# Two transformer layers on eight cores: norm roots by logarithm and exponential, last head pairs in a written-out order, experts begun by halves

## The chip, the cores and the metric

One Trainium2 chip, all 8 cores. Each core computes the whole network for its own batch element of 512 tokens by 128 features; no core talks to another. The time is that of the slowest core, in device microseconds (us).

## The reference

```python
x = L0_attn_x                                      # (8, 512, 128)
x = x + layernorm(attn0(layernorm(x)))             # 16 heads of 8, window 128, plus a latent branch and a gate
x = x + layernorm(ternary_mlp(layernorm(x)))       # 128 -> 512 -> 128, weights in {-1, 0, 1}
x = x + layernorm(attn1(layernorm(x)))             # 16 heads of 64, causal, q/k rms-norm and rope
x = x + layernorm(moe(layernorm(x)))               # 8 experts, top 2

def layernorm(x):  return (x - mean(x)) / sqrt(var(x) + 1e-5)

def moe(x):
    probs = softmax(x @ gate_w.T)                  # (tokens, 8)
    topw, sel = top_k(probs, 2); topw /= topw.sum(-1)
    gu = einsum('th,efh->etf', x, gate_up_w)       # 2 x 512 columns an expert
    hact = gu[..., 512:] * gelu(gu[..., :512])
    return einsum('eth,te->th', einsum('etf,ehf->eth', hact, down_w), combine(topw, sel))
```

There are eight norms: norm 0 ahead of the first attention, then two around each join (1 and 2, 3 and 4, 5 and 6), and norm 7 at the end.

## The kernel before

All five engines run streams written out by hand, tied by semaphores; the order of the calls in each stream is the order of execution. Tokens lie in T = 4 tiles of 128. Products that need more than bf16 are split: a value is a high bf16 part and a low bf16 part (the remainder), and three products high x high, high x low and low x high are summed in PSUM.

**Norms.** `layer_norm_stats` on VectorE makes mean and variance. For norms 1 to 4 ScalarE takes the square root (`root`) and VectorE the reciprocal; for norms 0, 5, 6 and 7 VectorE adds epsilon and GpSimd raises to the power -0.5 (`inverse_root`). In GpSimd's stream the root of norm 0 stands ahead of the memset of `v0` (128 x 2048). `add_block` normalises a branch and adds it to x, `norm_rows` normalises x, `take_means` corrects x afterwards. `keep_clock_up` issues matmuls whose result nobody reads, so that TensorE isn't idle: 20 at the head, 32 behind the second attention, 5 ahead of the router.

**Second attention.** Heads go in 8 pairs p. For a pair there are projections (`project`), turned q and k (`turn_part`), row scores for the maxima (`rows1`, units 0 to 2, read by VectorE's `unit_max`), turned maxima (`turn_max1`, ScalarE's `copy_max1`), column scores (`columns`, parts 0 to 2), two exponents a part on ScalarE (`exponents`: bf16, then fp32 in PSUM), the low part of the weights on VectorE (`low_weights`), and the values (`values1`, for each head of the pair, 30 products), which `attention_rows` on VectorE divides by the row sums. A loop over s skews the pairs: at step s it has the columns of pair s, the rows of s + 1, and the values of s - 2. The output projection goes by chunks of one pair: `turn_chunk(k)` transposes into bank 6, ScalarE copies (`take_chunk`), `output(k)` adds eight fp32 matmuls into bank 7. `OUT_AT` says after which part of which step TensorE does the next chunk, `TAKE_AT` where ScalarE copies it; the values of pairs 6 and 7 come in steps 8 and 9, and chunks 6 and 7 behind them. Beside this GpSimd makes the low parts of the experts' weights (`split_chunk`), for which SP loads fp32 chunks in two slots.

**Experts.** Norm 6's result is transposed into bank 7; ScalarE copies it twice over 512 columns (`xmT` in fp32, `xh` high in bf16), VectorE makes the low part, TensorE the router's logits from `xmT`. Then 64 half steps k of 256 tokens: `up(k)` has 12 products in one of `RING` = 6 banks; ScalarE's Gelu, VectorE's `product(k)`; every second k ScalarE's `high_h1(n)` and GpSimd's low part; `down(n)` runs `LAG` = 7 half steps behind (12 products of 128 columns). VectorE does the router's steps after the products in `ROUTER`, and `combine(e)` adds each expert with its weight. The exponential of the router's softmax is taken ahead of the first Gelu, with one change of ScalarE's table between them.

## Time and profile before

| | us |
|---|---|
| median of 3 runs | 312.56 |
| lowest and highest of them | 300.61, 313.07 |
| profiled execution | 300.79 |
| its span on the slowest core (core 1) | 298.9 |
| spans of the cores | 295.5 to 298.9 |

On core 1 the second attention's pairs run from about 100 to 214.5 us, the norms between it and the experts to 221.5, the experts to 291, the last norm and the stores to the end. In timelines the columns are: start in us, length in us, engine (PE is TensorE's matmuls, PEld its weight loads, DVE VectorE, ACT ScalarE, POOL GpSimd, SP the engine that issues most DMAs), line, operation with output and inputs, count; in brackets how long the engine had been idle and what released it.

### The profile page before, as it was taken

The page shows a single profiled execution, that of the slowest core. Times are in us where ns is not written, and L with a number is a line of the kernel's source. Part 1 is how long each engine was busy: PE and PEld are TensorE (multiplying, and loading weights), DVE is VectorE, ACT ScalarE, POOL GpSimd, SP SyncE. Part 2 cuts the span into 40 slices and gives each one's busy share as a digit, 9 for nine tenths or more (in the row PEclk, how much of TensorE's full clock was granted, in tenths as well). Part 3 has the DMA queues.
Part 4 walks back from the last instruction along what each step waited for, and adds up shares of the span by engine and source line. Part 5 has one row for each costly group of instructions (what it writes and reads, how often), then busy time and mean ns, then how long its engine had stood idle before and what let it go on. Part 6 is the DMA issues. An engine that isn't in the chain of part 4 may idle for free.

```text
span 298.9 us, 6958 instructions; the slowest of 8 cores (295.5 to 298.9 us)
## 1 busy us (share of the span) xinstructions
PE 259.7 (87%) x2767; PEld 190.6 (64%) x2767; DVE 201.8 (68%) x476; ACT 173.0 (58%) x323; POOL 155.3 (52%) x144
## 2 busy tenths in 40 slices
PE   8799988997674878989999988998899899999970
PEld 3345656573332866667777766777548799999960
DVE  3766395358568478999999997446266855555545
ACT  1376954472341575998978974655117466666640
POOL 1535039920000399988897862567013465665551
PEclk9999999999979597999999997999999999999996
DMA  7999500063000220001210200454000000000001
GB/s 154 254 212 202 117 2 0 3 69 73 0 2 0 56 85 3 0 28 47 71 48 26 73 2 0 143 154 131 2 0 1 2 4 0 2 2 3 0 2 35
DMA packets 7040, 15.04 MB, mean 50 GB/s; under 512 B 1984, under 2 KB 4192, under 8 KB 6624
## 3 DMA queue, kind: packets, MB, share of 16 engines
q1 hardware_dynamic: 6288, 11.08, 12.9%
q0 software_dynamic: 288, 3.15, 6.8%
q10 hardware_dynamic: 432, 0.37, 0.8%
q8 instruction: 22, 0.36, 0.5%
q14 instruction: 10, 0.08, 0.1%
HBM read 17.48 MB, written 0.26 MB: 59 GB/s over the span
## 4 chain that ended last, share of the span: by engine, by line
PE 45%; DVE 30%; ACT 10%; issue 8%; POOL 4%; DMA 1%; POOLq 0%; DVEq 0%; ACTq 0%
PE ps L719 40%; DVE mxw L1478 5%; DVE region L1486 5%; DVE bst L1210 2%; DVE ve L1462 2%; DVE gu_b L1454 2%; DMA x<-in_x 1%; ACT ps L649 1%; DVE region L1466 1%; POOL region L469 1%; DVE vmem L1470 1%; DVE x L1244 1%; ACT region L648 1%; POOL rstd L353 1%; PE ps L730 1%
## 5 line engine op out<-in xcount | busy, mean ns | idle before, releaser
L719 PE MATMUL ps<-region 128*128 128x256 bf16 (+7 forms) x428 | 53.4, 290 | 4.4 <-DVE mxw L1478 2.2
L469 POOL TENSOR_TENSOR region<-stage,region 128x512 bf16<-128x512 f32 x32 | 36.9, 1158 | 32.1 <-ACT region L704 32.0
L719 PE MATMUL ps<-masks_b,ident_b 128*128 128x128 bf16 (+2 forms) x265 | 47.6, 290 | 1.6 <-DVE mxb L1288 0.7
L719 PE MATMUL ps<-xh,gu_b 128*128 128x256 bf16 x384 | 46.7, 273 | 0.0
L1579 DVE TENSOR_TENSOR stage<-region,ps 128x256 f32<-128x256 f32 x64 | 26.2, 419 | 24.8 <-ACT region L710 24.6
L719 PEld LDWEIGHTS ps<-region 64*128 64x128 bf16 (+3 forms) x428 | 25.1, 98 | 21.4 <-DVE mxw L1478 4.0
L719 PEld LDWEIGHTS ps<-xh,gu_b 128*128 128x128 bf16 x384 | 36.4, 98 | 3.7
L719 PEld LDWEIGHTS ps<-masks_b,ident_b 128*128 128x128 bf16 x265 | 20.9, 99 | 23.1 <-issue 10.4
L710 ACT ACTIVATE region<-ps 128x256 f32<-128x256 f32 x64 | 23.8, 384 | 18.0 <-PE ps L719 17.9
L719 PE MATMUL ps<-wqkv_f,norm 128*128 128x128 f32 x192 | 29.7, 308 | 2.7 <-DVE gu_b L1454 1.9
L1478 DVE TENSOR_REDUCE mxw<-ps 128x2 bf16<-128x1024 f32 (+3 forms) x32 | 25.7, 825 | 5.5 <-PE ps L719 5.5
L719 PEld LDWEIGHTS ps<-wqkv_f,norm 128*128 128x128 f32 x192 | 26.4, 216 | 4.4 <-DVE gu_b L1454 3.3
L1288 DVE TENSOR_REDUCE mxb<-ps 128x2 bf16<-128x512 f32 (+1 forms) x28 | 18.2, 687 | 15.0 <-PE ps L719 14.7
L719 PE MATMUL ps<-down_b,region 128*128 128x128 bf16 x384 | 26.5, 219 | 2.0 <-POOL region L469 2.0
L1486 DVE TENSOR_TENSOR region<-ps,region 128x1024 bf16<-128x1024 f32 (+1 forms) x24 | 24.9, 1041 | 3.8 <-ACT ps L649 3.7
L648 ACT ACTIVATE region<-ps 128x1024 bf16<-128x1024 f32 (+1 forms) x24 | 21.2, 884 | 9.7 <-PE ps L719 9.7
L719 PEld LDWEIGHTS ps<-down_b,region 128*128 128x128 bf16 x384 | 23.6, 98 | 3.7 <-POOL region L469 3.1
L432 POOL TENSOR_TENSOR stage<-gu_b,csq 128x256 f32<-128x256 f32 x16 | 11.6, 724 | 26.7 <-ACT gu_b L605 26.7
L704 ACT CAST region<-stage 128x512 bf16<-128x512 f32 x32 | 19.6, 613 | 3.5 <-DVE stage L1579 3.5
L649 ACT ACTIVATE ps<-ps 128x1024 f32<-128x1024 f32 (+1 forms) x24 | 21.2, 883 | 0.0
L440 POOL TENSOR_TENSOR gu_b<-gu_b,stage 128x512 f32<-128x512 f32 x16 | 20.3, 1267 | 0.9
L445 POOL TENSOR_TENSOR gu_b<-gu_b,rinv 128x512 f32<-128x512 f32 x16 | 16.7, 1042 | 7.4 <-issue 5.0
(198 smaller groups left out, 460.0 us busy)
## 6 DMA issues: line engine op xcount, KB each, us to landing
gu_b<-in_gu POOLq DMA_DIRECT2D x1, 2048.0 KB, 23.1
stage<-in_gu SPq DMA_DIRECT2D x4, 512.0 KB, 3.7
first_w<-in_gu SPq DMA_DIRECT2D x4, 512.0 KB, 4.4
wqkv_f<-in_wqkv SPq DMA_DIRECT2D x1, 1536.0 KB, 17.4
down_b<-in_down POOLq DMA_DIRECT2D x1, 1024.0 KB, 10.5
stage<-in_down SPq DMA_DIRECT2D x2, 512.0 KB, 4.0
first_w<-in_down SPq DMA_DIRECT2D x2, 512.0 KB, 4.9
first_w<-in_w SPq DMA_DIRECT2D x2, 256.0 KB, 4.7
```

The source lines that it names most:

```text
L440: pool.tensor_tensor(rot1[a], rot1[a], rot2[a], ALU.add).then_inc(b_z, 1)
L445: pool.tensor_tensor(zn[p % 2][a].rearrange("p (k d) -> p k d", d=HD1), rot1[a].rearrange("p (k d) -> p k d", d=HD1), rinv[:, a, :].unsque ...
L469: pool.tensor_tensor(h1[:, n % 4, 1, :], h1f[:, n % 4, :], h1[:, n % 4, 0, :], ALU.subtract)\
L648: act.activation(dst, src, ACT.Exp, scale=SCALE1).then_inc(e1, 1)
L649: act.activation(src, src, ACT.Exp, scale=SCALE1).then_inc(e1, 1)
L704: act.copy(h1[:, n % 4, 0, :], h1f[:, n % 4, :]).then_inc(h1_hi, 1)
L710: act.activation(gact[:, k % RING, :], ps[:, k % RING, 0:256], ACT.Gelu).then_inc(gelu_done, 1)
L719: return pe.matmul(o, l, r, start=start, stop=stop, skip_group_check=True)
L1288: dve.tensor_reduce(mxb[:, g, qb, 2 * half:2 * half + nh], bank(n % 2).rearrange("p (h n) -> p h n", h=nh), X, ALU.max).then_inc(mx0_done, 1)
L1478: last = dve.tensor_reduce(mxw[:, p % 2, qb, :].rearrange("p (h d) -> p h d", h=2)[:, :, 0:1], ps[:, 4:6, col:col + (qb + 1) * P], X, ALU.max)
L1486: dve.tensor_tensor(q[:, 1], ps[:, slot1(i):slot1(i) + 2, 0:(b - a) // 2], q[:, 0], ALU.subtract)\
L1579: dve.tensor_tensor(h1f[:, n % 4, 256 * half:256 * half + 256], gact[:, k % RING, :], ps[:, k % RING, 256:512], ALU.mult).then_inc(h1_read ...
```

## The change

- Every norm's root is `exp(-0.5 * ln(var + eps))`: two instructions on ScalarE (`root`). GpSimd's `inverse_root` with its constant, VectorE's add and reciprocal, and two table changes on ScalarE go. GpSimd's memset of `v0` becomes its first instruction. The centring in norm 7 waits for the variance.
- TensorE's last steps of the second attention are written out instead of looped: the same calls, with chunks, values and columns interleaved in another order; pair 7's values go to banks 0 and 1, key blocks 0, 1, 3 ahead of 2, and chunk 7 is turned into bank 2. VectorE's order has `attention_rows(6, 1)` earlier and one joint division for pair 7. `TAKE_AT` moves ScalarE's copies of chunks 3 and 4.
- The fillers ahead of the experts become 24 instead of 32, and 5 more go. Transposes of norm 6 are split over banks 7 and 6; copies and low part are made by halves of 256 tokens; the logits follow `up(1)`.
- In `up` the product with the low part of x comes last; in `down` the products with the low part of h1 come last (`down_low`), and at the very end behind both last downs. The last low part of h1 is made by VectorE.
- The router's exponential is taken between Gelu 5 and Gelu 6 (`EXP_AT`), with a table load on either side; the router's steps on VectorE come later (`ROUTER`).

```diff
-TAKE_AT = {(6, 0): (0,), (6, 1): (1,), (6, 2): (2, 3), (7, 0): (4,), (7, 2): (5,), (8, 0): (6, 7)}
+LAST = PAIRS - 1
+TAKE_AT = {(6, 0): (0,), (6, 1): (1,), (6, 2): (2,), (7, 0): (3,), (7, 1): (4,), (7, 2): (5,), (8, 0): (6, 7)}
-ROUTER = (4, 5, 6, 8)
+ROUTER = (3, 8, 9, 11, 13)
+EXP_AT = 6
...
-            def inverse_root(n):
-                pool.wait_ge(var_ready, n + 1)
-                pool.tensor_tensor(rstd[:, :], ve[:, :], mhalf[:, 0:T], ALU.pow).then_inc(root_pool, 1)
-            pool.memset(mhalf, -0.5).then_inc(pool_step, 1)
-            inverse_root(0)
             pool.memset(v0, 0.0).then_inc(pool_step, 1)
...
             def root(n):
                 act.wait_ge(var_ready, n + 1)
-                act.activation(ve[:, :], mv[:, :, 1], ACT.Sqrt, bias=eps_ln[:, 0:1]).then_inc(root_act, 1)
+                act.activation(ve[:, :], mv[:, :, 1], ACT.Ln, bias=eps_ln[:, 0:1]).then_inc(root_ln, 1)
+                act.wait_ge(root_ln, n + 1)
+                act.activation(rstd[:, :], ve[:, :], ACT.Exp, scale=-0.5).then_inc(root_done, 1)
...
-            act.copy(xmT, bank(7))
-            act.copy(xh[:, 0, :], bank(7)).then_inc(xh_hi, 1)
+            for half in range(2):
+                q = slice(256 * half, 256 * half + 256)
+                act.wait_ge(xmT_ps, half + 1)
+                act.copy(xh[:, 0, q], ps[:, 7 - half, 0:256]).then_inc(xh_hi, 1)
+                act.copy(xmT[:, q], ps[:, 7 - half, 0:256]).then_inc(xmT_ready, 1)
...
+                if k == EXP_AT:
+                    act.wait_ge(lg_max, 1)
+                    act.preload_act_table_set("natural_log_exp_and_others")
+                    act.activation(pr[:, :, :], pr[:, :, :], ACT.Exp).then_inc(lg_exp, 1)
+                    act.preload_act_table_set("gelu_and_others")
                 act.activation(gact[:, k % RING, :], ps[:, k % RING, 0:256], ACT.Gelu).then_inc(gelu_done, 1)
...
+            def last_values(keys):
+                pe.wait_ge(lo1, 3 * LAST + (3 if 2 in keys else 2))
+                pe.wait_ge(v1_lo, PAIRS)
+                for hh in range(2):
+                    for qb in range(T):
+                        for j in keys:
+                            if j <= qb:
+                                last = block_value(hh, LAST, hh, qb, j, start=qb == 0 and j == 0, stop=2 in keys)
+                return last
...
+            turn_max1(LAST - 1)
+            values1(LAST - 3, 1)
+            turn_part(LAST, 1)
+            values1(LAST - 3, 0)
+            chunks(-1, 0)
+            columns(LAST - 1, 0)
+            rows1(LAST, 0)
+            chunks(0, 1)
+            columns(LAST - 1, 1)
+            rows1(LAST, 1)
+            chunks(1, 2)
+            rows1(LAST, 2)
+            columns(LAST - 1, 2)
+            output(2).then_inc(out_ps, 1)
+            turn_max1(LAST)
+            values1(LAST - 2, 1)
+            turn_chunk(3)
+            columns(LAST, 0)
+            values1(LAST - 2, 0)
+            chunks(3, 4)
+            columns(LAST, 1)
+            values1(LAST - 1, 1)
+            values1(LAST - 1, 0)
+            chunks(4, 5)
+            columns(LAST, 2)
+            output(5).then_inc(out_ps, 1)
+            last_values((0, 1, 3))
+            last_values((2,)).then_inc(pv1, 1)
+            turn_chunk(6)
+            output(6).then_inc(out_ps, 1)
+            turn_chunk(LAST)
             output(PAIRS - 1).then_inc(y_ps, 1)
-            keep_clock_up(32, 5, ident_b, masks_b[:, 0:512])
+            keep_clock_up(24, 5, ident_b, masks_b[:, 0:512])
...
+            down(NE * FC - 1)
+            down_low(NE * FC - 2)
+            down_low(NE * FC - 1)
...
+                if s == LAST - 1:
+                    attention_rows(LAST - 1, 1)
...
+            n = NE * FC - 1
+            dve.wait_ge(h1_hi, n + 1)
+            dve.tensor_tensor(h1[:, n % 4, 1, :], h1f[:, n % 4, :], h1[:, n % 4, 0, :], ALU.subtract).then_inc(h1_last, 1)
             combine(NE - 1)
```

(`chunks(a, b)` is `output(a)`, if there is one, and then `turn_chunk(b)`.)

## Rows read from the trace of the kernel before

**Rows 1.** The page: its head, the first engines' busy time, the chain by engine

```profile
span 298.9 us, 6958 instructions; the slowest of 8 cores (295.5 to 298.9 us)
...
PE 259.7 (87%) x2767; PEld 190.6 (64%) x2767; DVE 201.8 (68%) x476; ACT 173.0 (58%) x323; POOL 155.3 (52%) x144
...
PE 45%; DVE 30%; ACT 10%; issue 8%; POOL 4%; DMA 1%; POOLq 0%; DVEq 0%; ACTq 0%
```

**Rows 2.** Windows: stretch and length, busy us by engine (instructions), TensorE clock, DMA

```profile
180.20:184.00 3.80, 3.80 (x49) 2.95 (x50) 3.02 (x4) 1.60 (x3) 0.00 (x0) 0.55 0.00 0
186.90:214.50 27.60, 24.67 (x365) 20.19 (x364) 12.72 (x22) 14.11 (x20) 14.75 (x7) 1.00 0.40 116
224.60:239.70 15.10, 14.23 (x158) 12.47 (x158) 11.48 (x36) 10.12 (x25) 6.45 (x6) 1.00 0.01 2
239.70:287.00 47.30, 47.30 (x576) 44.03 (x574) 25.75 (x72) 30.14 (x72) 28.17 (x25) 1.00 0.01 2
```

**Rows 3.** Timeline around norms 1 and 5: start, length, engine, line, operation [idle before]

```profile
78.47 0.30 ACT L486 ACTIVATE ve<-mv,eps_ln 128x4 f32<-128x4 f32 x1 [1.29 <-DVE mv L1213]
...
79.01 1.12 DVE L1244 SCALAR_TENSOR_TENSOR x<-ps,rstd,x 128x128 f32<-128x128 f32 x4
...
215.88 0.17 DVE L1216 TENSOR_SCALAR ve<-mv 128x4 f32<-128x4 f32 x1
...
217.21 1.13 DVE L1244 SCALAR_TENSOR_TENSOR x<-ps,rstd,x 128x128 f32<-128x128 f32 x4 [1.17 <-POOL rstd L353]
```

**Rows 4.** Groups by line and form: busy us, mean ns, idle before with releasers

```profile
L469 POOL TENSOR_TENSOR region<-stage,region 128x512 bf16<-128x512 f32 x32 | 36.9, 1158 | 32.1 <-ACT region L704 32.0
...
L1579 DVE TENSOR_TENSOR stage<-region,ps 128x256 f32<-128x256 f32 x64 | 26.2, 419 | 24.8 <-ACT region L710 24.6
...
L1486 DVE TENSOR_TENSOR region<-ps,region 128x1024 bf16<-128x1024 f32 x16 | 19.5, 1220 | 3.5 <-ACT ps L649 3.4
...
L710 ACT ACTIVATE region<-ps 128x256 f32<-128x256 f32 x64 | 23.8, 384 | 18.0 <-PE ps L719 17.9
...
L618 ACT ACTIVATE ve<-ve,eps_rms 128x8 f32<-128x8 f32 x16 | 4.8, 303 | 0.2
...
L622 ACT ACTIVATE rinv<-ve 128x8 f32<-128x8 f32 x16 | 3.3, 209 | 0.5
```

**Rows 5.** Timeline of the head, norm 0 to its transposes

```profile
7.74 1.80 POOL L360 MEMSET vmem<- 128x2048 f32 x1
7.82 2.37 DVE L1230 TENSOR_SCALAR norm<-x,mv,rstd 128x128 f32<-128x128 f32 x4 [1.20 <-POOL rstd L353]
...
9.76 0.81 PE L730 MATMUL ps<-c_ident_f,norm 128*128 128x128 f32 x4 [1.46 <-DVE norm L1230]
```

**Rows 6.** Timeline of TensorE in the last pairs, where it waited

```profile
203.61 0.27 PE L719 MATMUL ps<-masks_b,ident_b 128*128 128x128 bf16 x2 [0.61 <-DVE region L1486]
...
206.97 2.01 PE L719 MATMUL ps<-vmem,region 128*128 128x65 bf16 x60 [0.60 <-DVE region L1495]
...
211.07 1.16 PE L719 MATMUL ps<-c_wo,region 128*128 128x128 f32 x8 [0.67 <-ACT region L655]
```

**Rows 7.** Timeline of the experts' start

```profile
222.60 0.59 ACT L693 COPY norm<-ps 128x512 f32<-128x512 f32 x1 [9.31 <-PE ps L1152]
...
223.72 0.97 PEld L719 LDWEIGHTS ps<-c_gate_w,norm 128*128 128x128 f32 x8 [0.58 <-ACT xh L694]
...
224.64 5.40 PE L719 MATMUL ps<-xh,gu_b 128*128 128x256 bf16 x48
...
225.51 1.28 ACT L698 ACT_TABLE_LOAD   x1
```

**Rows 8.** Timeline of the last combine and the last norm

```profile
290.97 1.13 DVE L1591 SCALAR_TENSOR_TENSOR stage<-ps,comb,stage 128x128 f32<-128x128 f32 x4 [2.30 <-PE ps L719]
...
293.53 0.68 DVE L1609 TENSOR_TENSOR stage<-stage,mv 128x512 f32<-128x512 f32 x1
...
295.18 1.14 DVE L1613 SCALAR_TENSOR_TENSOR stage<-stage,rstd,x 128x128 f32<-128x128 f32 x4 [0.97 <-POOL rstd L353]
```

More of the change, by code:

```diff
@@ L462, in _ @@
                 split_chunk(k)
-            inverse_root(5)
-            inverse_root(6)
-            for n in range(NE * FC):
+            for n in range(NE * FC - 1):
                 pool.wait_ge(h1_hi, n + 1)
@@ L470, in _ @@
                     .then_inc(h1_lo, 1)
-            inverse_root(7)
         @block.scalar
@@ L654, in take_chunk @@
                     act.wait_ge(out_ps, k - 2)
-                act.copy(aoT[k % 3], bank(6)).then_inc(aoT_ready, 1)
+                act.copy(aoT[k % 3], bank(turn_bank(k))).then_inc(aoT_ready, 1)
             def take_beside(p, part):
@@ L1101, in output, with chunks @@
                 return last
-            def chunk_beside(s, part):
-                for k in OUT_AT.get((s, part), ()):
-                    if k:
-                        output(k - 1).then_inc(out_ps, 1)
-                    turn_chunk(k)
+            def chunks(out, turn):
+                if out >= 0:
+                    output(out).then_inc(out_ps, 1)
+                turn_chunk(turn)
             pe.wait_ge(sel_set, 1)
-            for s in range(-FILL, PAIRS + 2):
+            for s in range(-FILL, LAST - 1):
                 last, now, rows, turn, new = (pair_at(s, k) for k in (-2, 0, 1, 2, 3))
@@ L1186, in down, with down_low @@
                     mm(o, h1[:, n % 4, 0, tile], down_b[:, 1, w], start=False, stop=False)
-                    last = mm(o, h1[:, n % 4, 1, tile], down_b[:, 0, w], start=False, stop=f == FC - 1)
+            def down_low(n):
+                e, f = divmod(n, FC)
+                if n < NE * FC - 1:
+                    pe.wait_ge(h1_lo, n + 1)
+                else:
+                    pe.wait_ge(h1_last, 1)
+                for t in range(T):
+                    tile = slice(t * P, (t + 1) * P)
+                    last = mm(ps[:, 7 - e % 2, tile], h1[:, n % 4, 1, tile], down_b[:, 0, n * P:(n + 1) * P],
+                              start=False, stop=f == FC - 1)
                 last.then_inc(dn_ps, 1)
@@ L1213, in layer_norm_stats @@
                     last = dve.bn_aggr(mv[:, t, :], bst[:, t, :])
-                if not 1 <= norms[0] <= 4:
-                    step(last)
-                    last = dve.tensor_scalar(ve[:, :], mv[:, :, 1], LN_EPS, None, ALU.add)
                 last.then_inc(var_ready, 1)
@@ L1527, in _ @@
                     low_weights(p, 1)
+            low_weights(LAST, 2)
+            attention_rows(LAST - 1, 0)
+            dve.wait_ge(pv1, 2 * LAST + 1)
+            dve.wait_ge(ao_done, 2 * LAST)
+            src = ps[:, 0:2, 0:260].rearrange("p h (t d) -> p h t d", t=T)
+            step(dve.reciprocal(r1[:, :, :], src[:, :, :, HD1]))
+            for hh in range(2):
+                h = 2 * LAST + hh
+                last = dve.tensor_tensor(ao[:, :, h * HD1:(h + 1) * HD1], src[:, hh, :, 0:HD1],
+                                         r1[:, hh, :].unsqueeze(2).to_broadcast([P, T, HD1]), ALU.mult)
+            last.then_inc(ao_done, 1)
             add_block(7, 2)
```

120 lines of the change are left out of this document (64 added, 56 removed).

## The prediction

> **What bounds the kernel now.** I read the head of the page first. The slowest core spans 298.9 us and the profiled execution took 300.8, so 1.9 us lie around the span; the cores reach from 295.5 to 298.9. TensorE is busy for 87% of the span and holds 45% of the chain that ended last, VectorE 30% [rows 1]. So TensorE's order of work sets the time where it is fed, and hand-overs set it in the rest. Then I took the windows. In the experts' steady part (239.7 to 287.0) TensorE is busy for all 47.30 us at clock 1.00 and VectorE for 25.75: an edit there is worth nothing. In the last pairs (186.9 to 214.5) TensorE idles 27.60 - 24.67 = 2.93 us, and in the first 15.1 us of the experts 0.87 [rows 2]. The rest can only come from stretches in which everyone waits for one thing: the norms, the first 10 us, the last 10. I read these as timelines.
>
> All sums are against the profiled execution, 300.8 us. The median of the three runs shown is 312.56; the profiled time agrees with their lowest (300.61), and my number is to be held against that one.
>
> **The roots of norms 5 and 6.** Now: VectorE adds epsilon, GpSimd raises to -0.5, VectorE goes on. From the add's start to the next use 217.21 - 215.88 = 1.33 us pass [rows 3]. Afterwards: Ln and Exp on ScalarE. The 128x8 forms of both run in the pair loop, 303 and 209 ns [rows 4], and hand-overs between ScalarE and VectorE take 0.03 (the square root at 78.47 for 0.30, the reciprocal's user at 79.01) [rows 3]. Sum: 0.30 + 0.03 + 0.21 + 0.03 = 0.57, so 0.76 gained each, **1.5** for both. ScalarE is idle then and holds the table that has both functions. `root(5)` and `root(6)` stand ahead of ScalarE's copy of the transposes, which needs norm 6 anyway. TensorE's 32 filler matmuls become 24: eight of 512 columns at 2.4 GHz, 1.7 us less beside a path 1.5 shorter, so they still end about when the transposes can start. If they outlasted it the gain would shrink by some tenths.
>
> **Norms 1 to 4.** Square root, hand-over and reciprocal take 79.01 - 78.47 = 0.54 [rows 3], the new pair 0.57: four times 0.03 lost, **-0.1**. The two table loads that go lay beside matmuls and VectorE's statistics, nothing for them.
>
> **Norm 0, the head.** VectorE normalises four tiles in 2.37 us, where the four tile steps of the last norm take 1.14 [rows 8]: GpSimd's memset of v0 starts at 7.74, lasts 1.80, and lies across it. Transposes start at 9.76, after an idle of 1.46, so the warm-up matmuls end at 8.30, and the transposes end at 10.57 [rows 5]. After the change the root is ready 0.8 us earlier (7.0), and the memset, no longer behind the root in GpSimd's queue, runs from about 0.7 to 2.5. Four tiles end near 7.0 + 1.1 = 8.1, the last transpose near 8.5 instead of 10.57: **2.0**. The fillers are issued by about 8.0 (their modelled end is 8.30), so they take nothing or 0.2 of it. The memset now lies beside VectorE's own memsets, the first of which releases the warm-up; no row of this execution shows two memsets at once. If that one waits (until about 2.5) the fillers start 1.6 later and 0.5 is left. Upper bound 2.05. I take 2.0, since the head of before shows nothing of a slow memset, and keep 0.5 for the range. No transfer stands in the way: the weights of the first projections were there when ScalarE's copy ended, and GpSimd's cast of the masks is wanted only some 5 us after the transposes.
> VectorE's tensor_scalar stands while GpSimd writes [rows 5]. The Trainium skill, in "SBUF — State Buffer", section "Who interferes with whom", calls the shared port pair an exclusive lock held for a whole instruction, and says that a VectorE instruction with at most one SBUF input outside the two-port modes does not contend. By that rule the gain is the 2.0; were memsets locked too it would be 0.5.
>
> **The last two pairs.** No matmul is added or removed; `last_values` issues the same 60 products in another order (key blocks 0, 1 and 3 first, then 2). So TensorE's 24.67 us stay and only the 2.93 of idle can change. There are five waits: 0.61 for VectorE's low part, 0.60 for the division of pair 6, 0.67 for the copy of chunk 6 [rows 6], and two more of this last kind, 0.37 for the copy of chunk 2 and 0.68 for that of chunk 7. I walked the new order with the starts that this timeline shows (an output chunk 1.0, as from 211.07 to the next; a turned chunk 0.47; `values1` 0.93, as 60 of its products take 2.01 with their drain at 206.97; columns 1.2, 1.3 and 0.75), ScalarE's exponents in pairs of 1.86 and 1.0, VectorE's low parts 1.2 [rows 4] and 0.6, from 186.9, up to which both orders agree. Row maxima of pair 7 come 1.6 earlier, because `rows1(7, 0)` is ahead of output 0. Columns of pair 7 start at 195.9, but exponents (7, 0) wait for `values1(5, 0)`, which is moved behind those columns: they start at 198.1. `values1(6)` and output 4 stand where the 0.61 was, and output 5 where the 0.60 was. ScalarE ends exponents (7, 2) at 205.9, VectorE the low part at 206.6, inside the first part of `last_values` (205.8 to 207.2): no wait, 0.6 to spare. Then turn 6 at 207.6, its copy, output 6 at 208.9; VectorE's reciprocal and two products run beside it, ready at 208.8; turn 7 into bank 2 at 209.9, output 7 at 211.2, end near 212.4 against 214.5. **2.1**. From below 1.0, if two of the new hand-overs come late by one exponent half (0.6 each); from above 2.9, all idle.
> VectorE's `attention_rows(6, 1)` waits between two low parts; behind it stands low part (7, 1), which has its exponents only later, so it holds nobody. GpSimd's remaining chunks and SP's loads for them hang on `turn_part(7, 1)`, unmoved, and end near 209, well ahead of the experts.
>
> **The experts' start.** Now, from the copy of the transposes (222.60): two copies of 512, logits at 223.72, first `up` at 224.64, table load of 1.28 at 225.51 and the first Gelu right behind it at 226.8 [rows 7]. Afterwards each half is copied and split alone. A half-wide copy is estimated at 0.38, as the 256-wide Gelu [rows 4]. Half 0 is copied from 222.0 (two of four transposes), its low part follows the second copy and VectorE's 0.42 [rows 4] at 223.2; half 1's at 223.9. `up(0)` issues four high products from 222.6 and waits about 0.2; `up(1)` ends at 224.1; the logits take 224.64 - 223.72 = 0.92 to 225.0. Two ups are then behind, 1.25 to 1.3 us of work, where before the first began at 224.64: **0.9** so far. The Gelu table is loaded by 224.7, so the first Gelu is 2.1 earlier.
> Against it: at k = 6 ScalarE leaves its stream for load, Exp, load: 1.28 + 0.23 + 1.28 = 2.8 us, some 228.6 to 231.4. Behind it stand Gelu 6 and all `high_h1`; VectorE's products and TensorE's `up(12)` (ring of 6) and `down` wait for these. Ups 6 to 11 and downs 0 and 1 cover TensorE until 232.8; the high part that `down(2)` needs is there at 232.75, its low part (GpSimd, 1.16 [rows 4]) only at 234.0. The four-times-two high products are issued first now (0.43), so about 0.75 is lost once. VectorE's router steps (about 6 us in all) lie between products 3 and 14 and fit in its slack (a period of 1.96 us of TensorE holds 1.1 of VectorE). By the walk 16 ups and 5 downs are done at 238.0, before at 239.7: **1.7** in all. From below -1.2 (the whole 2.8 exposed instead of 0.75, and 0.87 idle again), from above 2.4 (no stall).
> Load and following Gelu are 1.3 us apart in the rows [rows 7]. The Trainium skill, "ScalarE: Activation LUTs", section "Rules for kernel authors", says to do all of one set before switching and to budget about 2.7 us a switch. By that figure the detour is 5.6 us, an estimate, and 2.8 more are lost.
>
> **The experts' end.** Now the last two downs wait for GpSimd's low parts (1.16 each, one after the other), and the last combine starts at 290.97 after 2.30 us idle [rows 8]. Afterwards VectorE does the last low part itself (0.69 at most, the nearest row is 0.68 for 512 columns of fp32 [rows 8]) once two things are over. Combine 6 ended 2.30 before 290.97, at 288.7. Low part 31 was there one down (0.9) before 290.97, at 290.0; 2 x 1.16 earlier, at 287.7, ScalarE had delivered high part 30, and one copy of 0.6 later high part 31, at 288.3. So the low part is there at 289.4. All high products and `down_low(30)` are done by then; four products of 0.06 remain. The combine starts near 289.75: **1.2**. Bounds 0.7 (GpSimd's low part 30 delays it) and 1.3.
>
> **Norm 7.** The centring (0.68) starts at 293.53, the last tile steps at 295.18 [rows 8]. Ln and Exp (0.57) now end beneath the centring, which starts 0.05 earlier: 293.47 + 0.68 + 0.05 = 294.2, **1.0**. Bounds 0.8 and 1.1.
>
> **Sum.** 2.0 - 0.1 + 2.1 + 1.5 + 1.7 + 1.2 + 1.0 = 9.4 us; 300.8 - 9.4 = **291.4**.
>
> **Rivals.**
> *ScalarE's detour is exposed:* the +2.9 between the 1.7 and its lower bound, 294.3. For it: nothing but a ring of six covers 2.8 us. Against: 1.7 us of TensorE's work are queued. The skill's budget for a switch would give 294.2.
> *The memset is blocked:* 1.5 less, 292.9.
> *The clock:* between 180.20 and 184.00 TensorE ran at 0.55 of its clock, near 1.2 GHz, after idles in the 2 us ahead; 3.8 x 0.45 = 1.7 us were lost [rows 2]. A shifted schedule can bring such a dip to another place or core: 293.1. The cores' spread of 3.4 us is of this kind and acts in both directions, also for my forecast.
> *Slower:* VectorE's router queue and ScalarE's detour add up with nothing beside them, because TensorE has run out of ring at each. That is 2.8 + about 6 + two hand-overs of 0.3 = 9.4, less the 0.9 of the earlier start, a loss of 8.5 against other gains of 7.7: 301.6. It decides once more than 8.6 of the 9.4 are exposed. Against it: VectorE is idle a quarter of this stretch [rows 2].
>
> **How the numbers follow.** Chances: forecast 0.56, detour exposed 0.18, memset 0.10, clock 0.10, slower 0.06. The forecast's own bounds (last pairs 1.0 to 2.9, start up to 2.4, ends 0.7 and 0.8) with the clock's play give 289 to 293.5. The range runs from 288.9 to 295.3 and takes in the three middle rivals. About 2% is what a measurement of this kernel can tell from no change; that bound is 294.8. Forecast, memset and clock lie below it (0.76), and a third of the detour case (0.06): 0.82 faster. The slower rival passes 307 only with several dips of the clock on top, a third of its chance: 0.02. The rest, 0.16, is within 2%.
>
> **What would show it.** Transposes of norm 0 starting near 8.1 and the first tile operation lasting 1.1; TensorE's idle from output 0 to output 7 near 1.4, both in chunk copies; one wait for a low part near `down(2)` under 1 us, and Gelu 6 right behind a second table load; combine 7 about 1.2 us after combine 6; ScalarE's Ln and Exp beneath the centring. Wrong would be: a late first filler, TensorE waiting for VectorE's products between ups 12 and 20, or a wait ahead of `last_values`.

## The result, and the profile after

The changed kernel took 306.55 us (median of six executions, 306.05 to 307.05), the kernel before, measured beside it, 312.62 (300.01 to 313.07, six). The comparison gives 1.021 [1.018, 1.025]. It sets the changed kernel against the two executions of before that took 300.0 and 300.6. The forecast was 291.4, from 288.9 to 295.3: missed by 15 us and outside its range.

In all six executions of the changed kernel two to six cores had TensorE's clock held at 0.81 for half of the span, called "the hold" from here on; the four of before at 312.6 to 313.1 are counted with them by their times, since their cores are not on record and every later execution of before above 311 us had such cores. So 1.021 sets times with the hold against times without it and says nothing of the edits: against the four long times of before (median 312.8) the changed kernel is 6.3 us shorter.

The page of the changed kernel's profiled execution (306.05 us), its head, first engines and chain:

```profile
span 304.3 us, 6928 instructions; the slowest of 8 cores (288.1 to 304.3 us)
...
PE 273.5 (90%) x2751; PEld 202.6 (67%) x2754; DVE 200.9 (66%) x469; ACT 178.9 (59%) x338; POOL 149.8 (49%) x138
...
PE 79%; DVE 10%; ACT 5%; issue 2%; POOL 2%; DVEq 0%; POOLq 0%; ACTq 0%
```

Against [rows 1] TensorE is busy 13.8 us longer, with 2751 matmuls on record instead of 2767, and its share of the chain went from 45% to 79%. The same work got slower. The view of the cores says where:

```profile
core 0: 290.5 us, clock 0.965
core 1: 288.1 us, clock 0.972
core 2: 303.5 us, clock 0.873
...
core 6: 304.3 us, clock 0.868
```

Cores 0 and 1 ended 12 to 16 us before the others, which execute the same program. Windows of this execution (columns as in [rows 2]), three of core 6 and then one of core 1:

```profile
96.00:100.00 4.00, 3.28 (x15) 2.94 (x15) 0.79 (x2) 1.16 (x3) 0.00 (x0) 0.50 0.00 0
...
114.00:258.00 144.00, 138.99 (x1562) 108.94 (x1563) 105.72 (x210) 97.83 (x182) 84.67 (x74) 0.81 0.13 38
...
262.00:266.00 4.00, 4.00 (x46) 3.61 (x44) 1.34 (x4) 2.46 (x6) 1.86 (x2) 0.89 0.02 4
...
114.00:258.00 144.00, 136.12 (x1741) 109.20 (x1742) 111.85 (x229) 105.24 (x204) 93.55 (x82) 1.00 0.13 38
```

In the same 144 us core 6 gets through 1562 matmuls and core 1 through 1741; between 262 and 266 the clock of core 6 rises again, in the middle of the experts. The 0.50 from 96 to 100 us is not the hold: core 1 shows it too. In the experts two `up`s and a `down` repeat every 1.98 us on core 1 and every 2.37 on core 6. (By its code an `up` has six products, three for each of its two blocks of columns, not the 12 said above; a group x12 of its rows is two `up`s.) The duration of one matmul there grows less than this period, as successive ones overlap. Durations from 239 to 258 us in ns (least, median, most), core 1 first, then core 6:

```profile
L722 PE MATMUL ps<-xh,gu_b x120: 272/273/273, 238.8 to 257.9; 128*128 128x256 bf16 x120
...
L722 PE MATMUL ps<-xh,gu_b x98: 302/306/306, 238.9 to 257.9; 128*128 128x256 bf16 x98
```

What this costs is read by comparing one event on both cores. Timeline of VectorE, core 1 and then core 6: norm 4's tiles, and the statistics of norm 5 behind the last output chunk.

```profile
94.99 1.12 DVE L1292 TENSOR_SCALAR norm<-x,mv,rstd 128x128 f32<-128x128 f32 x4 [0.60 <-ACT rstd L480]
208.60 0.89 DVE L1279 BATCH_NORM_STATS2 bst<-ps 128x6 f32<-128x128 f32 x4 [3.58 <-PE ps L722]
...
94.98 1.12 DVE L1292 TENSOR_SCALAR norm<-x,mv,rstd 128x128 f32<-128x128 f32 x4 [0.60 <-ACT rstd L480]
218.93 0.89 DVE L1279 BATCH_NORM_STATS2 bst<-ps 128x6 f32<-128x128 f32 x4 [4.16 <-PE ps L722]
```

At 95 us these two cores agree to 0.01 us. By norm 5 core 6 is 10.3 us late, and by the statistics of norm 7 (282.3 and 298.4) 16.1. So the hold cost this core 16 us. The edits show on the undisturbed core. [Rows 2 to 8] are of core 1 of before, so core 1 is compared with core 1. Windows of the last pairs and of the experts' start there:

```profile
183.30:208.60 25.30, 23.92 (x365) 20.12 (x362) 12.66 (x21) 14.47 (x20) 14.76 (x7) 1.00 0.44 127
...
215.08:230.70 15.62, 14.98 (x165) 13.46 (x165) 9.87 (x29) 12.36 (x27) 5.79 (x5) 1.00 0.00 1
```

And core 1's timeline, in order of time: head, last pairs, norm 5, experts' start, end.

```profile
0.74 1.80 POOL L355 MEMSET vmem<- 128x2048 f32 x1 [0.29 <-POOLq L1776]
...
0.92 0.48 DVE L1319 MEMSET xh<- 128x512 bf16 x1 [0.92 <-PEq L1776]
...
6.32 1.12 DVE L1292 TENSOR_SCALAR norm<-x,mv,rstd 128x128 f32<-128x128 f32 x4 [0.67 <-ACT rstd L480]
...
7.76 0.60 PE L733 MATMUL ps<-c_ident_f,norm 128*128 128x128 f32 x4
...
205.14 1.16 PE L722 MATMUL ps<-c_wo,region 128*128 128x128 f32 x8 [0.68 <-ACT region L649]
...
207.41 1.16 PE L722 MATMUL ps<-c_wo,region 128*128 128x128 f32 x8 [0.68 <-ACT region L649]
...
209.94 0.30 ACT L478 ACTIVATE ve<-mv,eps_ln 128x4 f32<-128x4 f32 x1 [2.59 <-DVE mv L1282]
210.27 0.20 ACT L480 ACTIVATE rstd<-ve 128x4 f32<-128x4 f32 x1
...
214.12 1.01 PE L1196 MATMUL ps<-c_ident_f,stage 128*128 128x128 f32 x4 [0.38 <-DVE stage L1292]
...
221.24 1.28 ACT L708 ACT_TABLE_LOAD   x1
...
222.78 1.28 ACT L710 ACT_TABLE_LOAD   x1
...
226.53 0.40 PE L722 MATMUL ps<-down_b,region 128*128 128x128 bf16 x4 [0.52 <-POOL region L462]
...
279.76 0.89 DVE L1686 TENSOR_TENSOR region<-stage,region 128x512 bf16<-128x512 f32 x1
...
281.14 1.13 DVE L1670 SCALAR_TENSOR_TENSOR stage<-ps,comb,stage 128x128 f32<-128x128 f32 x4 [0.49 <-PE ps L722]
...
284.35 1.14 DVE L1695 SCALAR_TENSOR_TENSOR stage<-stage,rstd,x 128x128 f32<-128x128 f32 x4
```

From these rows and the same events of before (start to start; of before, the first statistics stand at 5.14, columns (6, 0) at 185.74, the statistics of norm 5 at 214.54, the tiles of norm 6 at 221.06, the last `up`s at 285.28; of the changed kernel, at 4.36, 182.15, 208.60, 213.63 and 276.46; the `up`s at 239.74 are numbers 16 and 17, here at 230.72):

| Stretch | before, us | after, us | gained | predicted |
|---|---|---|---|---|
| head, statistics to first projection | 6.20 | 4.77 | 1.43 | 2.0 |
| last pairs, columns (6, 0) to norm 5 | 28.80 | 26.45 | 2.35 | 2.1 |
| norms 5 and 6, to the tiles of 6 | 6.52 | 5.03 | 1.49 | 1.5 |
| experts' start, to the `up` at 239.74 | 18.68 | 17.09 | 1.59 | 1.7 |
| experts' end, last `up` to last combine | 5.69 | 4.68 | 1.01 | 1.2 |
| norm 7, last combine to last tiles | 4.21 | 3.21 | 1.00 | 1.0 |

Together 8.9 of the predicted 9.5 (9.4 with the 0.1 of norms 1 to 4). Core 1's whole span fell by 10.8. Its x landed 0.78 earlier, which is not the change's, and 1.38 more came between the head and the last pairs, where no term of the prediction stands. A fall of the clock behind norm 4 that only before has on this core is worth more than that, 1.7 (other stretches up to there took 0.3 back). Windows of before's core 1, which has it, and core 4, which has not:

```profile
106.00:124.00 18.00, 14.63 (x130) 11.22 (x129) 14.46 (x21) 13.18 (x28) 17.22 (x20) 0.91 0.06 15
...
106.00:124.00 18.00, 13.65 (x133) 10.00 (x133) 15.84 (x24) 13.79 (x28) 17.30 (x19) 1.00 0.01 1
```

From the statistics of norm 4 to those of norm 5 core 1 of before takes 119.5 us and core 4 117.8; in the changed kernel's execution core 1 has the clock at 1.00 there.

### The profile page after: what moved, and what is told of

It reads as the page before. It is cut to its first block, busy times and chain, and to the rows that moved or that the text cites. A ratio compares the mean times of both kernels' runs of the same rounds, so it can differ in the third digit from the quotient of the medians.

```text
span 304.3 us, 6928 instructions; the slowest of 8 cores (288.1 to 304.3 us)
## 1 busy us (share of the span) xinstructions
PE 273.5 (90%) x2751; PEld 202.6 (67%) x2754; DVE 200.9 (66%) x469; ACT 178.9 (59%) x338; POOL 149.8 (49%) x138
## 4 chain that ended last, share of the span: by engine, by line
PE 79%; DVE 10%; ACT 5%; issue 2%; POOL 2%; DVEq 0%; POOLq 0%; ACTq 0%
PE ps L722 72%; PE ps L1002 2%; PE ps L1108 1%; DVE mxw L1540 1%; PE ps L1062 1%; PE ps L733 1%; DVE region L1499 1%; DVE bst L1279 1%; DVE stage L1670 1%; DVE mxb L1350 1%; POOL gu_b L440 1%; ACT region L555 1%; PE ps L874 1%; DVE gu_b L1516 1%; DVE region L1497 0%
## 5 line engine op out<-in xcount | busy, mean ns | idle before, releaser
L722 PE MATMUL ps<-region 128*128 128x256 bf16 (+7 forms) x428 | 56.5, 308 | 5.0 <-DVE mxw L1540 2.2
L462 POOL TENSOR_TENSOR region<-stage,region 128x512 bf16<-128x512 f32 x31 | 35.9, 1160 | 46.8 <-ACT region L700 46.8
L722 PE MATMUL ps<-xh,gu_b 128*128 128x256 bf16 x384 | 51.6, 290 | 0.2 <-ACT xh L692 0.2
L722 PEld LDWEIGHTS ps<-xh,gu_b 128*128 128x128 bf16 x384 | 38.4, 104 | 6.4 <-ACT xh L692 0.5
L722 PE MATMUL ps<-wqkv_f,norm 128*128 128x128 f32 x192 | 31.5, 322 | 1.5 <-DVE gu_b L1516 0.7
L722 PEld LDWEIGHTS ps<-wqkv_f,norm 128*128 128x128 f32 x192 | 28.5, 231 | 2.0 <-issue 1.0
L722 PE MATMUL ps<-down_b,region 128*128 128x128 bf16 x384 | 28.2, 227 | 0.1
L722 PEld LDWEIGHTS ps<-down_b,region 128*128 128x128 bf16 x384 | 25.5, 102 | 1.5 <-DVE region L1686 0.3
```

What stands on the lines that cost most here:

```text
L462: pool.tensor_tensor(h1[:, n % 4, 1, :], h1f[:, n % 4, :], h1[:, n % 4, 0, :], ALU.subtract)\
L722: return pe.matmul(o, l, r, start=start, stop=stop, skip_group_check=True)
```

## Experiments

The questions are two: are the terms real on a chip without the hold, and does the changed kernel draw the hold? Theory: the edits are worth about 9 us, and the hold hangs on chip and moment. First rival: the change shifts the schedule so that the hold comes. Second rival: the edits gain less than the traces suggest, ScalarE's detour or the memset taking it back.

**The changed kernel again.** No edit.

> The changed kernel as it is, beside before on one chip. Two theories on why it measured slower although its cores 0 and 1 span 290.5 and 288.1 us, where before has 295.5 to 298.9. Chance: in every kernel some executions have cores whose clock is held at 0.81 from about 106 us for some 160 us, and before has them as often; then about 2 executions in 3 of both kernels are long (before near 313, changed near 306), and now and then one of the changed kernel comes out at about 291. Cause: the change itself brings it on; then all executions of the changed kernel stay at 306 while before still shows some at 300. In cores with the clock at 1.00 both theories expect spans of 287 to 291.

292.05 us (six executions) against 300.61: 0.968 [0.965, 0.972]. The page of its profiled execution:

```profile
span 290.2 us, 6931 instructions; the slowest of 8 cores (287.8 to 290.2 us)
...
PE 254.2 (88%) x2754; PEld 187.3 (65%) x2754; DVE 200.4 (69%) x469; ACT 177.1 (61%) x338; POOL 149.7 (52%) x138
```

The same program, with TensorE busy for 254.2 us instead of 273.5. One of its six executions had the hold, and took 321.24.

Its times without the hold fall into two groups, 292.0 to 292.2 (three) and 290.2 (two), and its trace shows why. Cores 0, 1 and 7 end at 290.1 to 290.2, the other five at 287.8 to 288.3. Window of core 0, then of core 4:

```profile
32.00:38.00 6.00, 5.78 (x29) 3.44 (x27) 1.10 (x2) 5.25 (x10) 0.00 (x0) 0.72 0.33 98
...
32.00:38.00 6.00, 5.08 (x40) 3.19 (x42) 3.50 (x8) 4.91 (x8) 0.00 (x0) 1.00 0.27 93
```

Between 32 and 38 us the clock of the late cores falls to half for a while (0.50 from 35 to 37 us on core 0). In the four traces of the changed kernel without a hold 9 of 32 cores do so, and just these end at 290.1 to 290.5, all others at 287.8 to 288.4. None of 40 cores with the old roots does (before and the kernels below that keep them); with the roots alone 2 of 8 do, with roots and experts 4 of 8. So this fall of the clock came with the new roots, and the cores that have it end 2 us later. From the first projection to norm 1 core 0 takes 67.0 us and core 3 65.8. On the three late cores the transposes of norm 0 also start last (8.41 to 8.55, with the tiles ready from 6.8 to 7.6), as the warm-up matmuls last over 7.1 us there and 5.9 to 7.0 on the others. Whether the late start brings the fall was not tried.

Behind norm 4 the balance is the other way. The fall from 106 to 124 us that core 1 of before has (mean 0.91) is there in 13 of 40 cores with the old roots and costs 1.0 to 1.8 us each; of the 50 cores without a hold that have the new roots (the changed kernel, the roots alone, roots with experts) one has it. No term of the prediction's sum stands for either.

**One part at a time.** First the roots alone on the kernel before:

```diff
-                act.activation(ve[:, :], mv[:, :, 1], ACT.Sqrt, bias=eps_ln[:, 0:1]).then_inc(root_act, 1)
+                act.activation(ve[:, :], mv[:, :, 1], ACT.Ln, bias=eps_ln[:, 0:1]).then_inc(root_ln, 1)
+                act.wait_ge(root_ln, n + 1)
+                act.activation(rstd[:, :], ve[:, :], ACT.Exp, scale=-0.5).then_inc(root_done, 1)
...
-            inverse_root(5)
-            inverse_root(6)
```

> Before with the roots alone (Ln and Exp on ScalarE for all norms, memset of v0 first). On cores whose clock is not held down: 4.0 us less than before (1.4 at the head as the changed kernel's trace shows, 1.5 at norms 5 and 6, 1.0 at norm 7, 0.1 back at norms 1 to 4), spans of 291.5 to 295. If the change at the head brings on the held clock (cores reach the pairs 1.4 us earlier, and nothing else differs there), no execution is below 300; by chance alone about a third are near 297.

296.74, 0.986 [0.983, 0.990]: 4.1 us less by the ratio, as expected, but not as it was made up. TensorE's and VectorE's rows on its core 0, where the 32 fillers are still those of before:

```profile
210.61 7.07 PE L713 MATMUL ps<-masks_b,ident_b 128*128 128x512 bf16 x32
215.84 1.12 DVE L1217 TENSOR_SCALAR stage<-x,mv,rstd 128x128 f32<-128x128 f32 x4 [0.60 <-ACT rstd L475]
217.52 0.60 PE L1146 MATMUL ps<-c_ident_f,stage 128*128 128x128 f32 x4
```

The transposes start 1.7 us behind the first tile, where before has 0.5: the fillers outlast the shorter chain, and the gain of norm 6's root is lost. Part of the 4.1 is the fall of the clock behind norm 4 that goes. Then the last pairs' order alone:

```diff
-            for s in range(-FILL, PAIRS + 2):
+            for s in range(-FILL, LAST - 1):
...
+            last_values((0, 1, 3))
+            last_values((2,)).then_inc(pv1, 1)
```

> Before with the written-out order of the last pairs alone. Up to 182 us it is before, so the held clock, which begins near 106 us, must be as frequent as in before under every theory but one that sees noise between compilations. On cores not held: 2.1 to 2.4 us less, spans of 293 to 296.6.

299.87 (298.20 without the hold), 0.992 [0.989, 0.996]: 2.3 less. Four of its nine executions had the hold. Then the experts' edits alone:

```diff
-ROUTER = (4, 5, 6, 8)
+ROUTER = (3, 8, 9, 11, 13)
+EXP_AT = 6
...
-            keep_clock_up(32, 5, ident_b, masks_b[:, 0:512])
+            keep_clock_up(24, 5, ident_b, masks_b[:, 0:512])
```

> Before with the changes to the experts alone (24 fillers, halves, low parts last, exponential between Gelu 5 and 6, last low part on VectorE). On cores not held: 1.7 + 1.0 = 2.7 us less, spans of 292.8 to 296.2; the fillers end later than the chain here, since the norms keep their old roots, so nothing is lost by them. The held clock begins long before the experts: as frequent as in before.

301.08, 1.001 [0.999, 1.002]: nothing gained where 2.7 were expected. Its cores ended between 293.2 and 299.0. Timeline of TensorE on the slowest, core 4, and then on core 2, which ended first:

```profile
213.77 5.13 PE L725 MATMUL ps<-masks_b,ident_b 128*128 128x512 bf16 x23
220.77 1.01 PE L1158 MATMUL ps<-c_ident_f,stage 128*128 128x128 f32 x4 [1.87 <-DVE stage L1261]
221.73 2.52 PE L725 MATMUL ps<-xh,gu_b 128*128 128x256 bf16 x12
...
225.60 5.95 PE L725 MATMUL ps<-xh,gu_b 128*128 128x256 bf16 x36
...
218.28 1.01 PE L1158 MATMUL ps<-c_ident_f,stage 128*128 128x128 f32 x4 [1.87 <-DVE stage L1261]
219.24 1.78 PE L725 MATMUL ps<-xh,gu_b 128*128 128x256 bf16 x12
...
221.67 4.09 PE L725 MATMUL ps<-xh,gu_b 128*128 128x256 bf16 x36
```

With the old roots, 1.5 us longer, 24 fillers end 1.87 us before the transposes. On core 4 the granted clock then fell to about half. Windows of core 4 and core 2:

```profile
222.00:226.00 4.00, 3.88 (x23) 3.10 (x21) 2.25 (x5) 2.55 (x5) 0.00 (x0) 0.58 0.00 0
...
222.00:226.00 4.00, 4.00 (x43) 3.63 (x41) 2.54 (x8) 3.05 (x7) 1.71 (x2) 1.00 0.01 2
```

From the transposes to the end of the eighth `up` core 4 took 10.8 us and core 2 7.5: 3.3 us. All eight cores had the same idle; cores 0 and 4 had the fall, the other six did not. Two runs say whether the fillers are the cause: roots and experts together, where the chain ahead of the transposes is short again,

> Before with the new roots and the new experts, without the last pairs' order. Alone the roots gave 4.1 us and the experts nothing, both together with the pairs 9.5. Theory: the experts' 24 fillers fit only the chain of norms 5 and 6 that is 1.5 us shorter; with the old roots they end early, TensorE idles and the clock falls at the experts' start on some cores. Then roots and experts together give the sum of their own terms, 4.1 + 2.7 = 6.8 us, ratio about 0.977. Rival: the experts' terms were mis-sized, and the pairs' order is worth 5 beside them: then this kernel stays near 0.986.

294.57, 0.977 [0.973, 0.981], as the theory said; and the experts' edits alone with the old number of fillers:

```diff
-            keep_clock_up(24, 5, ident_b, masks_b[:, 0:512])
+            keep_clock_up(32, 5, ident_b, masks_b[:, 0:512])
```

> The experts alone (as in the run before of that name), with before's 32 fillers instead of 24. If the early end of the fillers ate the gain, this is 2.5 us faster than before (ratio 0.992) and no core shows a fall of the clock near 215 to 222 us. If the experts' edits are worth nothing by themselves, it stays at 1.00.

297.93, 0.989 [0.985, 0.993]. TensorE's timeline on its core 6:

```profile
211.88 7.07 PE L725 MATMUL ps<-masks_b,ident_b 128*128 128x512 bf16 x32
219.10 1.00 PE L1158 MATMUL ps<-c_ident_f,stage 128*128 128x128 f32 x4
```

Only 0.15 us of idle, no core with a fall there, and all cores end between 293.1 and 295.8. By the ratio that is 2.1 to 4.5 us. What each part is worth is better read behind norm 4, from the statistics of one norm to those of the next, on cores without a fall of the clock, where the cores of one kernel agree to 0.2 us:

| Kernel | norm 4 to 5 | 5 to 6 | 6 to 7 | 7 to the end | all, us |
|---|---|---|---|---|---|
| before | 117.8 | 3.9 | 73.7 | 6.8 | 202.2 |
| roots alone | 117.8 | 3.1 | 73.7 | 5.8 | 200.4 |
| last pairs alone | 115.4 | 3.9 | 73.7 | 6.8 | 199.8 |
| experts alone, 24 or 32 fillers | 117.8 | 3.9 | 71.3 | 6.8 | 199.8 |
| roots and experts | 117.8 | 3.1 | 70.6 | 5.8 | 197.3 |
| changed kernel | 115.4 | 3.1 | 70.6 | 5.8 | 194.9 |

So alone the roots gain 1.8, the pairs 2.4 and the experts' edits 2.4 us, and all together 7.3, where the prediction has 7.5 for this stretch. The 0.7 above the sum of the three is norm 6's root, which gains only once 24 fillers stand beside it. With 24 fillers and the old roots the experts' edits are worth the same 2.4 on six cores, and the fall of the clock takes it back on the two others, of which one ends last.

**ScalarE's detour.** In the changed kernel the router's exponential and its two table loads become a copy, so the experts' weights are not the reference's:

```diff
-                    act.preload_act_table_set("natural_log_exp_and_others")
-                    act.activation(pr[:, :, :], pr[:, :, :], ACT.Exp).then_inc(lg_exp, 1)
-                    act.preload_act_table_set("gelu_and_others")
+                    act.copy(pr[:, :, :], pr[:, :, :]).then_inc(lg_exp, 1)
```

> The changed kernel without the router's exponential and its two table loads: a copy of the same 128x32 stands in its place, so the experts' weights are not the reference's. This prices ScalarE's detour of 2.8 us. By my walk only the wait ahead of the low products of down 2 goes, 0.5 us of TensorE, and the end moves by 0.5 or less (ratio to the changed kernel above 0.998). The rival of an exposed detour says 2 to 3 us (289 for the changed kernel's 292).

291.25, 0.966 [0.963, 0.970], 0.8 us below the changed kernel's 292.05; the ratios overlap, but from norm 6 to norm 7 all eight cores take 69.67 us instead of 70.55. The detour costs 0.9, against the "about 0.75" of the prediction and the 0.5 or less expected of this run, and not the 2.9 more of the rival.

**The memset.** In the changed kernel it is made to wait for norm 0's root, as before:

```diff
+            pool.wait_ge(root_done, 1)
             pool.memset(v0, 0.0).then_inc(pool_step, 1)
```

> The changed kernel with GpSimd's memset of v0 held back until norm 0's root is there, as before's order had it. It parts the head's gain: the root itself is 0.8 us of it, the memset's absence beside VectorE's tile operations the rest. The tile operations should take 2.4 us again instead of 1.1, and with the warm-up matmuls ending at 7.9 the first projection comes about 1.2 us later; all of it reaches the end, 293.2 for 292. If the first 60 us have slack elsewhere, the end moves less.

292.20, 0.970 [0.966, 0.974]. Timeline of its core 1:

```profile
7.05 2.48 DVE L1293 TENSOR_SCALAR norm<-x,mv,rstd 128x128 f32<-128x128 f32 x4 [0.67 <-ACT rstd L481]
7.07 1.80 POOL L356 MEMSET vmem<- 128x2048 f32 x1 [6.62 <-ACT rstd L481]
...
9.10 0.81 PE L734 MATMUL ps<-c_ident_f,norm 128*128 128x128 f32 x4 [0.40 <-DVE norm L1293]
```

The four tiles take 2.48 us again beside the memset instead of 1.12. The median of the cores' spans rose by 1.0 (288.1 to 289.1), but the time by 0.15 only, where 1.2 were expected: the slowest core ends at 290.3 to 291.0 in its executions and at 290.2 to 290.4 in three of the changed kernel's five above. In its trace the last (290.6 to 290.8) are two with the fall of the clock at 32 to 38 us (cores 2 and 6) and core 3, whose transposes of norm 0 start at 9.19. Times near 290.2, which 4 of the changed kernel's 19 executions without a hold reach, do not occur in its six.

**The size of the fillers.** 17 instead of 20 warm-up matmuls, since these now end last in the head; and, in a run of its own, 18 instead of 8 fillers at norms 2 and 4, where the clock stood at 0.50 on cores 1 and 6 (96 to 100 us above).

```diff
-            keep_clock_up(20, 1, xh[:, 0, 0:P], xh[:, 0, :])
+            keep_clock_up(17, 1, xh[:, 0, 0:P], xh[:, 0, :])
...
-            keep_clock_up(8, 6, ident_b, masks_b[:, 0:512])
+            keep_clock_up(18, 6, ident_b, masks_b[:, 0:512])
```

> The changed kernel with 17 instead of 20 warm-up matmuls at the head. In its traces the transposes of norm 0 start right when these end (7.76), though the tiles are ready from 6.6 to 7.4. Three full-speed matmuls of 0.21 fewer let them start up to 0.6 earlier, now paced by the tiles: 0.4 to 0.6 us less on every core whose x landed early, about none where it landed late. Ratio to the changed kernel 0.998 to 1.

> The changed kernel with 18 instead of 8 fillers ahead of the transposes of norms 2 and 4 (at 78 and 91 us). There the clock stands at half level for one or two stretches of 3.4 us on every core, and the first projections after norm 4 take 3.8 us where they take 2.0 at full level. If the fillers keep it up, up to 2 to 3 us less; if they run at the low level themselves they last 7.7 us instead of 3.8 and hold the transposes back, and it is 2 to 4 us slower.

291.56, 0.970 [0.969, 0.971], and 292.68, 0.973 [0.970, 0.975], beside 0.971 [0.968, 0.974] for the changed kernel in the same batch. Neither can be told from it. With 17 fillers four of eight cores still have the fall at 32 to 38 us; the second run spreads the cores wider (285.8 to 291.4).

**The last low part.** Back on GpSimd in the changed kernel:

```diff
-            for n in range(NE * FC - 1):
+            for n in range(NE * FC):
...
-            n = NE * FC - 1
-            dve.wait_ge(h1_hi, n + 1)
```

> The changed kernel with the last low part of h1 on GpSimd again. GpSimd's low part 31 can start only behind its part 30 (1.16 each), so the last four products come about 0.5 to 0.6 later (289.95 plus hand-over instead of 289.4 plus the same, as the difference was in my walk): ratio to the changed kernel 1.002. VectorE's share of the 1.0 won at the end would then be 0.5, the order of the products the other 0.5.

292.71, 0.973 [0.972, 0.975]; without a hold the changed kernel beside it had 292.19. Timeline of its core 1:

```profile
281.27 0.40 PE L722 MATMUL ps<-down_b,region 128*128 128x128 bf16 x4 [0.71 <-POOL region L462]
281.71 1.13 DVE L1667 SCALAR_TENSOR_TENSOR stage<-ps,comb,stage 128x128 f32<-128x128 f32 x4 [1.86 <-PE ps L722]
```

TensorE waits 0.71 instead of 0.15, and the combine comes 0.57 later, as does norm 7 on all cores (71.12 us behind norm 6 instead of 70.55). So 0.57 of the end's 1.01 is this edit; that the rest is the order of the products follows by subtraction.

**Does the change draw the hold?** The changed kernel three more times and the last pairs' order once more, on two other chips.

> The changed kernel once more, beside before, to count cores held at 0.81. So far the first result had such cores in 6 of 6 executions of the changed kernel and 4 of 6 of before; later ones 1 of 6 and 1 of 20. If it hangs on the chip and the moment and not on the kernel, both kernels show it alike here, whether seldom (ratio 0.968) or often. If the change favours it, the changed kernel shows it much more often than before in this row.

> The changed kernel once more, on whichever chip comes up, to count holds. If the hold at 0.81 belongs to chip and moment, kernel before and changed kernel have it about equally often in this batch, and the medians of the executions without it stand at 0.97 again. If the changed kernel draws it, it has it clearly more often than the kernel before here too (6 of 6 against 4 of 6 in the first measurement, 3 of 12 against 6 of 42 of the kernel before and of its parts later).

> The kernel before with the order of the last pairs alone, once more. Up to 182 us it is the kernel before, so it can't bring the hold, which begins at 99 to 106 us: 4 of 9 was scatter if it now stands at the share of the kernel before. Time without a hold: 0.992 of before, as in its first run.

> As the other run of the changed kernel in this batch: held about as often as the kernel before, 0.97 without a hold.

The changed kernel: 0.971 [0.968, 0.974], 0.971 [0.967, 0.975] and 0.973 [0.969, 0.976]; the pairs 0.991 [0.988, 0.994]. Executions with the hold, the before column counting the runs of before beside them:

| Chip | before | changed kernel | last pairs alone |
|---|---|---|---|
| first measurement (chip not on record) | 4 of 6 | 6 of 6 | |
| second | 1 of 20 | 1 of 6 | 4 of 9 |
| third | 2 of 11 | | |
| fourth | 3 of 11 | 2 of 6 | |
| fifth | 3 of 11 | 3 of 13 | 1 of 6 |

Beyond the first measurement: 9 of 53 before, 6 of 25 changed. Its five variants above (no detour, late memset, two sizes of fillers, low part on GpSimd) run the same pair loop and had it once in 27 executions, which makes 7 of 52 for the changed program and its near relatives. The roots alone (0 of 6), the experts alone (0 of 12, and 1 of 7 with 32 fillers) and both (1 of 6) add 2 of 31. The last pairs alone, which have the order of the kernel before up to 182 us and so can't by their order cause a hold that begins near 104, went from 4 of 9 to 1 of 6: shares of this size scatter. The first rival finds no support in 7 of 52 against 9 of 53; a small difference could not be seen in so few executions, and why the first measurement had it so often, whether by its chip, its moment or both, stays open.

With the hold on two cores the changed kernel took 304.7 to 307.4 us on these chips and before 311.1 to 314.1. So it is faster with the hold too, and loses 12.5 to 15 us to it.

## Why the prediction was wrong

**The step that failed is the clock**, in two places. The prediction put the clock at "3.8 x 0.45 = 1.7 us", a dip of one stretch [rows 2], and gave 293.1. What decided was another thing: a grant of 0.81 over some 160 us, which cost 16 us on one core and 14.5 of the kernel's time (306.55 against 292.05). And at the very start it said that the median of the runs shown was 312.56 and the profiled time the lowest of three, and held its number "against that one". Two of three times of the kernel before lay 12 us above, with no mechanism and no price beside them; the trace of 300.8 us could not show one, as none of its cores had the hold. A forecast for what will be measured needed a case "changed kernel with the hold": 291.4 + 12 = 303.4 by the two groups of before's times alone. With two of three times in the upper group its chance could not be small. Why the hold came in all six executions stays open.

The same rival, "a shifted schedule can bring such a dip to another place or core", came true in the small: at 32 to 38 us a fall of the clock that before does not have sets the slowest core, at 2 us. The prediction gave it 0.10 and named no place.

Point by point:
- **Head.** Predicted 2.0, was 1.4. GpSimd's memset and VectorE's lie side by side, 1.80 and 0.48 long: not blocked, that rival falls. The tiles took 1.12 (forecast 1.1) and ended at 7.44, 0.7 before the 8.1 of the prediction, as x had landed earlier. But the transposes start only at 7.76, right behind the warm-up matmuls, whose modelled end is 1.46 + 6.46 = 7.92. So "nothing or 0.2" for the fillers was the mis-sized term: with x there earlier they took 0.6 here, and on the three cores of the later trace that end last the transposes start 0.9 to 1.6 behind the last tile.
- **Roots.** 0.30 + 0.20 with hand-overs of 0.03: the Ln at 209.94, the Exp at 210.27. 1.5 was 1.49, with 24 fillers; beside the 32 of before only 0.8.
- **Last pairs.** 2.1 was 2.35. Idle fell from 2.93 to 25.30 - 23.92 = 1.38 (forecast 1.4), and two waits of 0.68 for chunk copies are what remains, as predicted.
- **Experts' start.** 1.7 was 1.6. The wait for one low part is 0.52 (forecast 0.75), at 226.53, behind the second table load. Load and next function are 1.29 apart. The Trainium skill, "ScalarE: Activation LUTs", section "Rules for kernel authors", budgets about 2.7 us a switch; the trace does not agree, and neither does the detour's 0.9 in all.
- **Experts' end.** 1.2 was 1.0: VectorE's low part took 0.89, not 0.69, beside GpSimd's.
- **Norm 7.** 1.0 was 1.00.
- **Rivals.** Detour exposed: refuted, 0.9 instead of 0.75 + 2.9. Memset blocked: refuted. Clock: came, in two sizes, as said. Slower by queues: no trace of it; the 306.55 has another cause.

On the later chips the medians of the changed kernel's four runs were 292.05 to 292.34 us, 0.6 to 0.9 above the forecast's number, beside 300.5 to 300.6 for the kernel before. That near hit is in part luck: behind norm 4 the terms gave 7.3 of 7.5, the head gave less than its 2.0, the clock took 2 us on the slowest core at 32 to 38 us and gave back up to 1.7 behind norm 4. Each term was within 0.6 us, and the first measured time was 15 us off.

## What to carry to other kernels

When the times of the kernel before fall into two groups, each group is a case of the forecast, with its own time and chance; ask for the granted clock of every core before choosing the trace to add up. Small falls of the clock move with the schedule as well: compare stretches on cores without one, and read off separately what the slowest core pays. Compare a changed kernel core by core with cores of equal clock before explaining a difference by the edit. And filler matmuls are sized to the chain that they cover: shorten the chain and cut the fillers together, for a cut alone left 1.87 us of idle and on two of eight cores cost more than the part gained, and a shorter chain alone left norm 6's root worth nothing.

## What the runs showed of the hardware

- The hold takes cores in pairs, (0, 1), (2, 3), (4, 5) or (6, 7): one to three of them in each execution of the changed kernel in the first measurement, on both dies in five of the six. In the one trace that shows it, it begins on all six cores between 104 and 106 us, at the pair loop, and ends on all six between 262 and 265, while the matmuls of the experts go on without a gap. Three later executions (321.24, 326.84 and 329.54 us, of three kernels) lost about 29 us: in these all four cores of one die had a mean clock of 0.80 instead of 0.87. None of them was traced. The Trainium skill, "TensorE: Matmul & The Clock Gate", section "Part 1: The HAM clock gate", tells of a current limiter that takes a whole die to 13/16 of the clock when three of its cores run dense matmuls, for as long as the load lasts. The level agrees (0.81). Where it speaks of the whole die, the trace does not agree: cores 0 and 1 stayed at 1.00 beside cores 2 and 3 of their die under the same load, and the hold ended before the load did. What sets it off was not tried.
- At the clock of 0.81 a 128x256 product took 306 ns instead of 273, and two `up`s and a `down` 2.37 us instead of 1.98. Of the 16.1 us lost, 10.3 went in the 114 us from norm 4 to norm 5 and 5.8 behind them.
- GpSimd's and VectorE's memsets (1.80 and 0.48 us) ran at once unhindered, while VectorE's tensor_scalar beside the same memset took 2.48 us for four tiles instead of 1.12.
- The same idle of 1.87 us on TensorE was followed by a fall of the clock to about half on cores 0 and 4 and by none on the six others: one schedule pays 3.3 us on one core and nothing on another.
- The warm-up matmuls of one program, 20 from 1.46 us on, last from 5.9 to 7.3 us on the eight cores of one execution.
